# Moving one chunk's feed-forward tiles into its own scan slots, and re-dividing the state sums between TensorE and VectorE

### Which function is being tuned?

```python
proj = xn @ W_in.T                       # x and gate, 2048 each
x = silu(conv4(x) + conv_b)
ts, Bm, Cm = rms(x @ W_x.T)              # 64, 16, 16
dt = softplus(ts @ W_dt.T + b_dt)
state = state * exp(dt * A) + (dt * x) * B_t    # 16 states per channel, token by token
y = (sum over states of state * C_t + x * D) * silu(gate)
s = y @ W_out.T
H = xn @ W.T + b                         # feed-forward, 1024 x 1024
g = silu(H + (z * p_mix) @ Bmat * 0.5)   # z = xn @ A, p_mix: a router's mix of 8 experts
out = x_in + s * g
```

### What was edited?

`PE_U` for chunk 2 goes from 3 to 5 and `DV_U` from 2 to 3: TensorE sums units 0 to 4, VectorE makes the product for units 5 to 7 and adds them, and these adds come in steps 0, 1 and 2 of the next slot; `direct` and `gated` follow the last of them. Chunk 3's eight feed-forward tiles are computed in ticks 66, 68, ... 80 instead of 48, 50, ... 62; they stay in on-chip memory (`f_late`: buffers that are idle by then) and get their silu after the last exponential, so they are neither stored nor loaded. The quarters of the output tiles are placed differently within ticks 49 to 80, and from tick 66 on `rest` of an output tile runs in step 6 of the tile's second slot rather than step 1 of the slot after. The diff, with the changes of comments and empty lines left out:

```diff
--- before.py
+++ after.py
@@ -46,8 +46,8 @@
 
 
 
-PE_U = (2, 3, 3, 8)
-DV_U = (2, 2, 2, 4)
+PE_U = (2, 3, 5, 8)
+DV_U = (2, 2, 3, 4)
 ADD_U = tuple(NU - u for u in PE_U)
 POOL_U = tuple(NU - u for u in DV_U)
 SAVE_U = tuple(u if c % HALVES < HALVES - 1 else 0 for c, u in enumerate(POOL_U))
@@ -89,15 +89,20 @@
 
 def has_f(t):
 
-    return MT < t < 2 * MT or 2 * MT <= t < XT and t % 2 == 0
+
+    return MT < t < 2 * MT or (2 * MT <= t < 3 * MT or XT < t < TAIL) and t % 2 == 0
 
 
 def n_f(t):
-    return t - MT + 1 if t < 2 * MT else MT + (t - 2 * MT) // 2 + 1
+    if t < 2 * MT:
+        return t - MT + 1
+    return MT + (t - 2 * MT) // 2 + 1 if t < XT else MT + OT + (t - XT) // 2
 
 
 def f_of(t):
-    return (t % 2, (t - MT) // 2) if t < 2 * MT else (t // MT, t % MT // 2)
+    if t < 2 * MT:
+        return t % 2, (t - MT) // 2
+    return (t // MT, t % MT // 2) if t < XT else (NC - 1, (t - XT) // 2 - 1)
 
 
 def lagged(t):
@@ -111,17 +116,25 @@
 
 
 def n_f_of(c, i):
-    return 2 * i + c + 1 if c < 2 else n_f(MT * c + 2 * i)
+    return 2 * i + c + 1 if c < 2 else MT + OT * (c - 2) + i + 1
 
 
 def n_wf(t):
-    return (t - MT) // 2 + 1
+    return (t - MT) // 2 + 1 if t < XT else 2 * OT + (t - XT) // 2
 
 
 def adds(gs, q):
 
     c = gs // MT
-    return [(u, n) for u in range(PE_U[c], NU) for n in range(U) if u + (2 if u < POOL_U[c] else 1) == q]
+    if gs < 0:
+        return []
+    delay = NU - PE_U[c] if PE_U[c] == POOL_U[c] else 1
+    return [(u, n) for u in range(PE_U[c], NU) for n in range(U) if u + (2 if u < POOL_U[c] else delay) == q]
+
+
+def last_add(gs):
+
+    return max([q - NU for q in range(NU, 2 * NU) if adds(gs, q)] + [0])
 
 
 def build(nc, x, xt, w_in, w_x, w_s, w_g, w_o, w_f, a_w, lime, lime_t, b8, ident, blk, out):
@@ -189,6 +202,12 @@
 
         def p_f(t):
             return p_s0 if t == MT else p_s1
+
+        def f_late(i):
+
+            if i < 4:
+                return wx[:, i // 2, i % 2 * T:(i % 2 + 1) * T]
+            return (uo[:, 0, :], uo[:, 1, :], xc[:], sgo[:])[i - 4]
 
         def p_x(t):
             return ps[6 * (t % 2)] if t < MT else ps[0]
@@ -317,9 +336,10 @@
 
             def load_rest(no):
                 sp.wait_ge(st_o, 16 * no)
-                sp.wait_ge(st_g, 16 * n_f_of(no // OT, no % OT))
                 sp.dma_start(xo[:], xt[no // OT, no % OT]).then_inc(ld_r, 16)
-                sp.dma_start(go[:], g_d[no // OT, no % OT]).then_inc(ld_r, 16)
+                if no < OT * (NC - 1):
+                    sp.wait_ge(st_g, 16 * n_f_of(no // OT, no % OT))
+                    sp.dma_start(go[:], g_d[no // OT, no % OT]).then_inc(ld_r, 16)
 
             def x_stores(gx):
                 sp.wait_ge(act_u, gx + 1)
@@ -428,10 +448,15 @@
                     sp.dma_start(wf[:], w_f[0]).then_inc(ld_f, 16)
                     load_g(MT)
                     load_g(MT + 1)
-                if has_f(t) and (t % 2 == 1 or t >= 2 * MT) and n_f(t) < n_f(XT - 2):
+                if has_f(t) and t < XT and (t % 2 == 1 or t >= 2 * MT):
                     sp.wait_ge(pe_f, n_f(t))
                     sp.wait_ge(act_fc, n_f(t))
                     i = (f_of(t)[1] + 1) % OT
+                    sp.dma_start(wf[:], w_f[i]).then_inc(ld_f, 16)
+                if XT < t - 1 < TAIL - 1 and has_f(t - 1):
+                    sp.wait_ge(pe_f, n_f(t - 1))
+                    sp.wait_ge(act_fc, n_f(t - 1))
+                    i = f_of(t - 1)[1] + 1
                     sp.dma_start(wf[:], w_f[i]).then_inc(ld_f, 16)
                 if t % MT == MT - 1 and MT < t < XT - 1:
                     sp.wait_ge(pe_g, t - MT + 1)
@@ -599,6 +624,9 @@
                     if t == MT:
                         pe.wait_ge(ld_zp, 16 * 2)
                         pe.wait_ge(act_sg0, 1)
+                    elif t > XT:
+                        pe.wait_ge(act_sg, XT - MT)
+                        pe.wait_ge(act_fc, n_f(t) - 1)
                     else:
                         pe.wait_ge(act_sg, t - MT)
                 for k in range(KH // 2 * part, KH // 2 * (part + 1)):
@@ -634,7 +662,7 @@
                     elif no <= OT * (NC - 1):
                         pe.wait_ge(dve_o, no)
                     else:
-                        pe.wait_ge(act_sg, XT - MT)
+                        pe.wait_ge(act_fc, n_f(TAIL - 1))
                         pe.wait_ge(dve_o, no - 1)
                 for k in range(MT // 4 * r, MT // 4 * (r + 1)):
                     ins = mm(bank, wo[:, k * P:(k + 1) * P], yb[:, k, :], start=(k == 0), stop=(k == MT - 1))
@@ -687,6 +715,8 @@
                         gate_part(t, 0)
                     if rows:
                         mean_squares(t // MT - 1)
+                    if t > 3 * MT:
+                        quarter(no, 2 * j)
                     sums(gs, 0 if t >= 2 * MT else 1)
                     if has_f(t):
                         feed_forward(t, 1)
@@ -706,29 +736,49 @@
                         gate_part(t, 1)
                     if t == 2 * MT - 1:
                         gate0(t)
-                    if t >= OLAG and j == 0:
-                        quarter(no, 0)
-                        quarter(no, 1)
-                    if t >= OLAG and (j == 1) == (no % OT == 0):
-                        quarter(no, 2)
-                    if t >= OLAG and j == 1:
-                        quarter(no, 3)
+                    if t > 3 * MT:
+                        quarter(no, 2 * j + 1)
+                        sums(gs, 3)
+                        sums(gs, 4)
+                    elif t >= OLAG:
+                        if j == 0:
+                            quarter(no, 0)
+                            quarter(no, 1)
+                        if (j == 1) == (no % OT == 0):
+                            quarter(no, 2)
+                        if j == 1:
+                            quarter(no, 3)
                 elif t == XT:
                     rows_of(t - 1)
+                    quarter(no, 2)
+                    mean_squares(t // MT - 1)
                     quarter(no, 3)
-                    mean_squares(t // MT - 1)
-                    sums(gs, 0)
-                    sums(gs, 1)
                     z_of(t - MT)
-                    sums(gs, 2)
+                    for q in range(PE_U[2]):
+                        sums(gs, q)
                 elif t < TAIL:
                     if t < TAIL - 1:
                         z_of(t - MT)
-                    quarter(no, 2 * j)
-                    sums(gs, 0)
-                    sums(gs, 1)
-                    quarter(no, 2 * j + 1)
-                    for q in range(2, NU):
+                    if j == 0:
+                        quarter(no, 0)
+                        sums(gs, 0)
+                        sums(gs, 1)
+                        quarter(no, 1)
+                        sums(gs, 2)
+                        sums(gs, 3)
+                        if no % OT > 0:
+                            quarter(no, 2)
+                    else:
+                        if no % OT == 0:
+                            quarter(no, 2)
+                        quarter(no, 3)
+                        sums(gs, 0)
+                        sums(gs, 1)
+                        feed_forward(t, 0)
+                        sums(gs, 2)
+                        sums(gs, 3)
+                        feed_forward(t, 1)
+                    for q in range(4, NU):
                         sums(gs, q)
                 else:
                     quarter(no, 2 * j)
@@ -803,12 +853,21 @@
                 f(uo[:, t % 2, :], xc[:], ACT.Silu).then_inc(act_u, 1)
 
             def f_to(t):
+                if t > XT:
+                    return f_late(f_of(t)[1])
                 return xo[:] if t == MT else fo[:]
 
             def f_copy(t):
                 act.wait_ge(pe_f, n_f(t))
                 act.wait_ge(ld_f, 16 * n_wf(t))
-                if t > LAG:
+                if t > XT:
+                    act.wait_ge(pe_x, XT)
+                    act.wait_ge(pe_ss, XT)
+                    act.wait_ge(act_u, XT)
+                    act.wait_ge(st_u[0], 16 * XT // 2)
+                    act.wait_ge(st_u[1], 16 * XT // 2)
+                    act.wait_ge(st_sg, 16 * (XT - MT))
+                elif t > LAG:
                     act.wait_ge(st_g, 16 * (n_f(t) - 1))
                 f(f_to(t), p_f(t), ACT.Identity, bias=wf[:, FW - 1:FW]).then_inc(act_fc, 1)
 
@@ -947,6 +1006,8 @@
                 if more and not rows:
                     z_first(gs + 1)
                 exps(gs, 2)
+                if t - 1 > XT and has_f(t - 1):
+                    f_copy(t - 1)
                 save(gs, 1)
                 if rows:
                     roots(t // MT - 1)
@@ -980,6 +1041,11 @@
                 if t == LAG:
                     f_copy(t)
 
+            f_copy(TAIL - 1)
+            nc.scalar.preload_act_table_set("silu_and_others")
+            for i in range(OT):
+                f_out(XT + 2 + 2 * i)
+
         @block.vector
```

(29 more changed lines are left out.)

### Where does the old version spend its time?

The page is one execution under the profiler, slowest core; times in us unless marked ns, Lnnn a source line. Parts: engine busy times, 40 slices in busy tenths (PEclk is TensorE's granted clock), DMA queues, the critical chain, the costliest instruction groups (busy, mean ns, idle before and its releaser), DMA issues.

```text
span 2463.6 us, 19720 instructions
## 1 busy us (share of the span) xinstructions
PE 2272.9 (92%) x5404; PEld 970.6 (39%) x5404; DVE 2097.6 (85%) x2547; ACT 1297.3 (53%) x2306; POOL 2003.3 (81%) x869
## 2 busy tenths in 40 slices
PE   7999999999998999999999999999985888888889
PEld 4553344444443343334433343334432333333334
DVE  4424899999997999999999999999999999999801
ACT  4655466655664566555566555665555454444300
POOL 0004889999997999999999999999999999999700
PEclk9999999999999999999999999999997999999999
DMA  4436233332326533333347433233335221211333
GB/s 157 153 119 237 71 105 104 106 99 76 105 95 243 207 108 115 125 103 114 125 152 293 137 109 117 99 118 122 104 104 220 76 78 61 67 58 58 103 132 115
DMA packets 137581, 301.32 MB, mean 122 GB/s; under 512 B 22208, under 2 KB 38848, under 8 KB 133376
## 3 DMA queue, kind: packets, MB, share of 16 engines
q1 hardware_dynamic: 137472, 300.07, 35.8%
HBM read 228.18 MB, written 71.70 MB: 122 GB/s over the span
## 4 chain that ended last, share of the span: by engine, by line
PE 42%; DVE 30%; issue 10%; POOL 9%; ACT 7%; DMA 1%; SPq 0%; DVEq 0%; ACTq 0%; POOLq 0%
PE ps L530 17%; DVE hb L1119 10%; DVE da L1119 9%; PE ps L640 6%; PE ps L622 6%; POOL hb L1260 6%; PE ps L605 6%; DVE ps L1148 4%; ACT da L878 4%; POOL hb L1272 3%; DVE hb L1136 3%; PE da L530 2%; PE ps L557 1%; PE ps L495 1%; DVE xc L1088 1%
## 5 line engine op out<-in xcount | busy, mean ns | idle before, releaser
L1260 POOL TENSOR_TENSOR hb<-dtu,bb 128x1024 f32<-128x1024 f32 x512 | 1194.2, 2360 | 38.5 <-DVE dtu L1104 38.2
L878 ACT ACTIVATE da<-ndt,aex 128x512 f32<-128x512 f32 x1024 | 682.6, 686 | 859.8 <-DVE hb L1136 596.3
L1272 POOL TENSOR_TENSOR hb<-hb,cb 128x1024 f32<-128x1024 f32 x352 | 829.3, 2359 | 105.9 <-ACT states L885 83.4
L622 PE MATMUL ps<-hb,idt 128*128 128x512 f32 x1024 | 478.2, 605 | 55.3 <-DVE hb L1136 27.8
L640 PE MATMUL ps<-yb,wo 128*128 128x512 f32 x1024 | 473.5, 617 | 59.9 <-DVE xo L1170 49.6
L1119 DVE TENSOR_TENSOR_SCAN hb<-da,hb 128x512 f32<-128x512 f32 x384 | 454.5, 1210 | 39.5 <-ACT da L878 35.9
L1119 DVE TENSOR_TENSOR_SCAN hb<-da,states,hb 128x512 f32<-128x512 f32 x320 | 392.0, 1267 | 13.5 <-ACT da L878 12.7
L1148 DVE TENSOR_TENSOR ps<-ps,hb 128x512 f32<-128x512 f32 x512 | 347.8, 679 | 40.4 <-PE ps L622 31.6
L530 PE MATMUL ps<-xn,wx 128*128 128x512 f32 x768 | 346.7, 605 | 4.3 <-issue 4.3
L530 PE MATMUL ps<-xn,wg 128*128 128x512 f32 x768 | 340.8, 593 | 4.4 <-ACT fo L813 4.4
L640 PEld LDWEIGHTS ps<-yb,wo 128*128 128x128 f32 x1024 | 201.6, 199 | 324.4 <-issue 324.4
(11 more groups left out here) (127 smaller groups left out, 1683.7 us busy)
## 6 DMA issues: line engine op xcount, KB each, us to landing
wx<-w_in SPq DMA_DIRECT2D x64, 512.0 KB, 3.7
wo<-w_o SPq DMA_DIRECT2D x64, 512.0 KB, 3.5
wg<-w_g SPq DMA_DIRECT2D x48, 512.0 KB, 3.5
u_d<-uo SPq DMA_DIRECT2D x64, 256.0 KB, 2.0
ui<-u_d SPq DMA_DIRECT2D x64, 256.0 KB, 3.2
bb<-bc_d SPq DMA_DIRECT2D x16, 1024.0 KB, 8.2
cb<-bc_d SPq DMA_DIRECT2D x16, 1024.0 KB, 6.4
sgi<-sg_d SPq DMA_DIRECT2D x64, 256.0 KB, 3.6
```

Source lines behind the costliest of these rows:

```text
L622: ins = mm(p_y, idt[:], hb[:, q, n, :], start=(q == 0 and n == 0), stop=(q == PE_U[c] - 1 and n == U - 1))
L878: f(da[:, n, :], ndt[:, gs % 2, :], ACT.Exp, scale=aex[:, gs % 2, k:k + 1]).then_inc(act_da, 1)
L1260: nc.gpsimd.tensor_tensor(hb[:, q], w, bb[:, q * U:(q + 1) * U, :], ALU.mult).then_inc(pool_b, 1)
L1272: nc.gpsimd.tensor_tensor(hb[:, q], hb[:, q], cb[:, q * U:(q + 1) * U, :], ALU.mult).then_inc(pool_c, 1)
```

### How long did it take before?

| what | value |
|---|---|
| time, median of 3 executions | 2464.77 us (2464.29 to 2468.21) |
| the profiled execution | 2465.85 us, span 2463.6 us, mean granted TensorE clock 0.974 |
| busy share of the span | TensorE 92%, VectorE 85%, GpSimd 81%, ScalarE 53% |
| GpSimd product of a unit (L1260, L1272) | 2.36 us |
| VectorE scan of one state (L1119) | 1.21 to 1.28 us |
| VectorE add into the sum (L1148) and product with C (L1136) | 0.68 us each |
| first scan of slot 32, 33, 47, 48 | 1338.74, 1373.33, 1848.71, 1881.80 us |
| copy of a finished 128x512 tile out of PSUM on ScalarE (L796) | 0.77 us |

### Faster or slower?

About level: a run takes 0.29% less time than it did.

The changed kernel takes 2457.68 us (median of 9 executions, 2455.94 to 2459.11) against 2464.77 us: ratio 0.9971, 95% interval 0.9963 to 0.9980, so 7.1 us faster where 21 were forecast. The profiled execution took 2455.94 us (span 2454.1, before 2463.6).

The account below looks back on a forecast made before the run. The prediction took no engine to lead alone around the change, with GpSimd setting chunk 3's slot. Chunk 2 -19 us, chunk 3 +2 and tail -3 summed to -20 us; it predicted 2444 us, range 2432 to 2456.

Parts of the forecast that it names:

- That all three engines lose work in chunk 2: Per slot of chunk 2: TensorE from 32.2 to about 31.7 us, VectorE 32.3 to 30.9, GpSimd 32.5 to 30.1.
- That the slot becomes 1.2 us shorter, -19 us in 16 slots: Chunk 2: at the same 95% use the 34.0 us slot becomes 33.3 by TensorE or 32.6 by VectorE; 1.2 us less taken.
- That the later release of the sums costs nothing, as TensorE has other work until then: Gated product moved to the next slot's third step: no cost, TensorE having projection, gate and a quarter of the output first.
- That chunk 3 stays with GpSimd and pays 2 us for the tile copies: Chunk 3: GpSimd still sets the slot; a 0.77 us copy enters ScalarE's exponentials every second slot, +2 us.
- That the tail gives 3 us: Tail: the old output tile's last product and add, between sums and output tile, run in the slot before: -3 us.
- The feared case: TensorE waits for the late gated product; chunk 2 slots about 35 us, chunk 3's 1 us longer, about 2494 us; slower 0.08.

### Why was the prediction wrong?

**Main cause.** The forecast of 2444 us, 21 us faster, was missed because moving the last adds, the x*D add (`direct`) and the gate's product (`gated`) two steps later in chunk 2 laid bare ScalarE's switch between the tables of exp and silu: VectorE waits 1.67 us in every slot (waits for ScalarE in 14 slots: 7.0 us before, 29.1 after). With the two table loads left out of these slots, and the silus there replaced by the identity, the changed kernel took 2435.76 instead of 2457.68 us; the same edit in the kernel before gave 2465.86, no gain. So the change turned a hidden cost of some 20 us into a visible one, and the gain of its other parts mostly went there.

**That all three engines lose work in chunk 2**: right. In 14 slots VectorE lost 14.4 us (forecast 1.4 us a slot, measured 1.03; the sum left out, among others, one copy of a last state a slot, 0.16 us, that comes with the unit whose product moves to VectorE), TensorE 12.0, GpSimd 30.2, and VectorE's waits for TensorE of up to 2.5 us every second slot went.

**That the slot becomes 1.2 us shorter, -19 us in 16 slots**: this term failed. It was 0.37 us a slot, 5.2 us in 14 slots. It came from scaling with a mean use of 95%, and such a share does not say what fills the other 5% (31.7 / 0.95 is 33.4 us, not 33.3, and the 1.2 us was taken from between the results for TensorE and VectorE). Without the table loads the slot was 32.10 us, 1.86 us under before: the gain that was forecast was there, behind the wait for ScalarE.

**That the later release of the sums costs nothing, as TensorE has other work until then**: this is the step that failed. TensorE's side was right. It did wait for the gate's product in chunk 2, but VectorE had no wait for TensorE in these slots:

```profile
PE ps L650 <- DVE sgi L1228: 17.3, 13, 1.8
```

The order of VectorE was not checked for what its old work at step 0 was covering. The trace of before showed it: behind step 0's second scan ScalarE copies two states, loads a table and makes the first exponential of step 1, about 2.2 us, and VectorE filled this time with an add, the x*D add and the gate's product; the scan of step 1 still waited 0.15 us. Taken away, the two last of these (1578.72 to 1580.20 us, 1.5 us) came back as wait: 1.67 - 0.15 = 1.5 us a slot. With the adds made one step after their products, so that both fall into step 0 again, the waits for ScalarE fell to 10.4 us in the 14 slots, though the kernel took 2513.45 us, as the adds then waited 64.8 us for TensorE's sums.

**That chunk 3 stays with GpSimd and pays 2 us for the tile copies**: the sign and the cause were right, the size too small: 4.0 us in 14 slots. GpSimd was busy 388.3 of 396.6 us there. The copy made VectorE's wait at step 3 of every second slot 0.87 instead of 0.29 us. With the copy moved behind step 5's exponentials the 14 slots were back at 392.6 us and the kernel took 2453.25 us.

**That the tail gives 3 us**: right, 4.2 us from the product for slot 63 to the end. The output tile now starts as soon as the last sum ends. In the chain of the kernel after, the two stand back to back (TensorE's last sums, then the output tile's first half):

```profile
2320.96 7.06 PE ps L650 x16
2328.03 6.88 PE ps L668 x16
```

**The feared case**, TensorE late for ScalarE and chunk 3 too full: did not come. But it was near: with the old division of the sums and the new order of TensorE's work the kernel took 2491.39 us, with the adds made one step after their products 2513.45 (in both TensorE waited for ScalarE's silu of x in every slot, 4.8 and 3.4 us), and with the output's last product and add (`rest`) of chunk 3 back in the slot after, 2482.26.

The Trainium skill, ScalarE: Activation LUTs, section What ACT_TABLE_LOAD costs, gives about 1283 ns for a load and about 1380 ns more for a drain. The first agrees with this trace, 1.28 us; the second is not seen here: the load starts 0.02 us after the exponentials end and the next silu 0.02 us after the load. The switch and its return cost 2.6 us a slot here, of which the change brought 1.5 us into sight.

### What carries over to other kernels?

Before an engine's work is moved or taken away, look at what the other engines do beside it: work that stands between two uses of a producer hides that producer's detours, and a wait as short as the 0.15 us here at such a place says that the cover may be only just long enough. An engine that is 53% busy, as ScalarE here, can set the slot if its list puts two table loads and two silus between two results that are waited for; so price a change by the next wait in the slot, not by busy shares. And parts of a change may only pay together: here the new place of `rest` in chunk 3, the division of the sums (with the late adds) and the late adds alone each lost 25 to 56 us when one of them was taken back.

### What did the runs show that was not expected?

- An edit's effect can hide in the spread of code that it does not touch. At tick 32, where a new chunk begins and the DMA engines are busy 0.99 and 1.00 of the time, TensorE stands idle in both kernels; in the trace of before TensorE was idle 4.30 us and its projection of 16 instructions then took 9.95 us, in that of after 3.21 us idle and 7.11 us. Mean granted clock over the 15 us around it was 0.81 and 1.00, and the distance between the two traces grew from 0.9 us to 4.9 there and was 4.7 at slot 31. Over the eight traces this slot took 54.8 to 58.8 us. For effects below 5 us the distances between marked instructions inside the changed stage told more than the totals.
- With the old division of the sums in the changed kernel TensorE was idle 77 of 500 us and was still what VectorE waited for in every slot: the sums stood behind 3.6 us of other matmuls, and for 67.8 of the 77 us TensorE itself waited for ScalarE's silu of x. With 98% busy time (441.98 of 449.36 us, table loads left out) VectorE had no wait for it. The place in the order, and whom the engine waits for, said more than the share.
